# Attention mask and quantised FFN in one kernel: Tanh, its scaling and row maxima by pairs, a first load in halves, and new instruction orders

## The diff under test

`tanhs`, `sigmoids` and `x_absmax` handle two row tiles in one instruction where they took one each; the waits are for the last of the two. The first group of `w_gate` is loaded and summed in two halves, and its sum takes a fifth column. The sequences of all engines are reordered; of them the parts up to about the first `silu` and the last units are shown.

```diff
-        wsum = sb("wsum", [P, 3, 4])
+        wsum = sb("wsum", [P, 3, 5])
...
+            def w_load_half(w, h):
+                sp.dma_start(STAGE[w][:, h * GROUP // 2:(h + 1) * GROUP // 2].rearrange("p (c d) -> p c d", d=D),
+                             w_gate[h * 256:(h + 1) * 256, :].rearrange("(c p) d -> p c d", p=P)).then_inc(s_wh[h], 16)
...
-            w_load(0, w_gate, 0); w_load(0, w_gate, 1); w_load(0, w_gate, 2); c_load(0, 1, 2); c_load(1, 2, 4)
-            w_load(0, w_gate, 3); x_load(0); x_load(1); w_load(1, w_up, 0); w_load(1, w_up, 1); w_load(1, w_up, 2)
...
+            x_load(0); w_load_half(0, 0); w_load_half(0, 1); w_load(0, w_gate, 1); w_load(0, w_gate, 2)
+            w_load(0, w_gate, 3); w_load(1, w_up, 0); c_load(0, 1, 2); w_load(1, w_up, 1); w_load(1, w_up, 2)
+            w_load(1, w_up, 3); w_transpose(0, 0); x_load(1); w_load(2, w_down, 0); w_load(2, w_down, 1)
...
             # TensorE
-            pre(0); pre_g(0); sims(0, 0); sims(0, 1); sims(0, 2); sims(0, 3); pre(1); pre_g(1); w_total(0)
...
-            a_transposes(0, 1); a_transposes(0, 2); a_transposes(0, 3); pre(2); pre_g(2); warm(8, 0); sims(2, 0)
-            warm(8, 1); gate(0); up(0); miss_total(1); sims(2, 1); w_total(2); sims(2, 2); gate(1); sims(2, 3)
...
-            gate(29); up(29); gate(30); up(30); down(11, 0); down(11, 1); gate(31); down(12, 0); down(12, 1)
-            up(31); down(13, 0); down(13, 1); down(14, 0); down(14, 1); down(15, 0); down(15, 1)
+            pre(0); pre_g(0); sims(0, 0); sims(0, 1); sims(0, 2); sims(0, 3); w_total(0); pre(1); pre_g(1)
...
+            a_transposes(0, 1); a_transposes(0, 2); a_transposes(0, 3); pre(2); pre_g(2); warm(8, 0); warm(8, 1)
+            sims(2, 0); gate(0); up(0); w_total(2); miss_total(1); sims(2, 1); gate(1); sims(2, 2); up(1)
...
+            down(9, 1); up(24); gate(25); up(25); gate(26); up(26); gate(27); up(27); down(10, 0); gate(28)
+            up(28); gate(29); up(29); down(10, 1); gate(30); down(11, 0); down(11, 1); gate(31); up(30)
+            down(12, 0); down(12, 1); up(31); down(13, 0); down(13, 1); down(14, 0); down(14, 1); down(15, 0)
...
             def tanhs(a, *js):
-                for j in js:
-                    act.wait_ge(sim_ready, NT * a + j + 1)
-                    if a and j == 0:
-                        act.wait_ge(aT_psum, NT * a)
-                        act.wait_ge(w_ready, NT * a)
-                    A(SIG[:, j, :], ROWS[a % 2][:, j, :], ACT.Tanh, scale=0.5).then_inc(tanh_ready, 1)
+                c = slice(js[0], js[-1] + 1)
+                act.wait_ge(sim_ready, NT * a + js[-1] + 1)
+                if a and js[0] == 0:
+                    act.wait_ge(aT_psum, NT * a)
+                    act.wait_ge(w_ready, NT * a)
+                A(SIG[:, c, :], ROWS[a % 2][:, c, :], ACT.Tanh, scale=0.5).then_inc(tanh_ready, len(js))
...
-            evac_hT(0); evac_GT(0); w_abs(0, 1); sims(0, 0); sims(0, 1); sims(0, 2); sims(0, 3); evac_hT(1)
-            counts(0, 0, 0); counts(0, 0, 1); counts(0, 1, 0); counts(0, 1, 1); counts(0, 2, 0); evac_GT(1)
-            counts(0, 2, 1); sims(1, 0); counts(0, 3, 0); counts(0, 3, 1); tanhs(0, 0); tanhs(0, 1); sims(1, 1)
-            w_abs(1, 0); w_abs(1, 1); sims(1, 2); sims(1, 3); tanhs(0, 2); w_abs(1, 2); tanhs(0, 3); w_abs(1, 3)
-            counts(1, 0, 0); counts(1, 0, 1); counts(1, 1, 0); w_round(1, 0); counts(1, 1, 1); counts(1, 2, 0)
-            w_round(1, 1); w_round(1, 2); counts(1, 2, 1); counts(1, 3, 0); centre(0, 0); x_squares(0, 0)
...
-            w_abs(2, 0); w_round(1, 3); w_abs(2, 1); sims(2, 0); w_abs(2, 2); sims(2, 1); tanhs(1, 3); silu(0)
+            evac_hT(0); evac_GT(0); sims(0, 0); sims(0, 1); sims(0, 2); sims(0, 3); w_abs(0, 1); counts(0, 0, 0)
+            counts(0, 0, 1); counts(0, 1, 0); counts(0, 1, 1); counts(0, 2, 0); counts(0, 2, 1); evac_hT(1)
+            counts(0, 3, 0); evac_GT(1); counts(0, 3, 1); w_abs(1, 0); sims(1, 0); w_abs(1, 1); w_abs(1, 2)
+            w_abs(1, 3); tanhs(0, 0, 1); sims(1, 1); sims(1, 2); tanhs(0, 2, 3); sims(1, 3); w_round(1, 0)
+            w_round(1, 1); counts(1, 0, 0); counts(1, 0, 1); w_round(1, 2); counts(1, 1, 0); counts(1, 1, 1)
+            w_round(1, 3); counts(1, 2, 0); counts(1, 2, 1); centre(0, 0); x_squares(0, 0); centre(0, 1)
...
+            x_squares(0, 3); w_abs(2, 3); evac_GT(2); counts(1, 3, 1); tanhs(1, 0, 1); w_abs(2, 0); w_abs(2, 1)
+            sims(2, 0); w_abs(2, 2); tanhs(1, 2, 3); silu(0); sims(2, 1); w_round(2, 0); silu(1); sims(2, 2)
...
             def x_absmax(a, *js):
-                for j in js:
-                    dve.wait_ge(xc_ready, NT * a + j + 1)
-                    V.tensor_reduce(amx[:, j:j + 1], ROWS[a % 2][:, j, :], AX.X, ALU.max, apply_absolute_value=True)
+                c = slice(js[0], js[-1] + 1)
+                dve.wait_ge(xc_ready, NT * a + js[-1] + 1)
+                V.tensor_reduce(amx[:, c], ROWS[a % 2][:, c, :], AX.X, ALU.max, apply_absolute_value=True)
...
+            def w_abs_half(w, h):
+                dve.wait_ge(s_wh[h], 16)
+                V.tensor_reduce(wsum[:, w, 4 * h:4 * h + 1], STAGE[w][:, h * GROUP // 2:(h + 1) * GROUP // 2], AX.X,
+                                ALU.add, apply_absolute_value=True).then_inc(s_wabs_dve, 1)
...
-            w_abs(0, 0); sim_stats(0, 0, 1); sim_stats(0, 2, 3); w_abs(0, 2); w_abs(0, 3); x_stats(0, 0, 1)
-            w_scale(0); w_quant(0, 0); w_quant(0, 1); w_quant(0, 2); x_stats(0, 2, 3); rank(0, 0); rank(0, 1)
...
+            w_abs_half(0, 0); w_abs_half(0, 1); sim_stats(0, 0, 1); sim_stats(0, 2, 3); x_stats(0, 0, 1)
+            w_abs(0, 2); x_stats(0, 2, 3); w_abs(0, 3); w_scale(0); w_quant(0, 0); w_quant(0, 1); w_quant(0, 2)
...
             def sigmoids(a, *js):
-                for j in js:
-                    pool.wait_ge(tanh_ready, NT * a + j + 1)
-                    G_.tensor_scalar(SIG[:, j, :], SIG[:, j, :], gam[:, 2:3], gam[:, 2:3],
-                                     ALU.mult, ALU.add).then_inc(sig_ready, 1)
+                c = slice(js[0], js[-1] + 1)
+                pool.wait_ge(tanh_ready, NT * a + js[-1] + 1)
+                G_.tensor_scalar(SIG[:, c, :], SIG[:, c, :], gam[:, 2:3], gam[:, 2:3],
+                                 ALU.mult, ALU.add).then_inc(sig_ready, len(js))
```

More of the change, by code:

```diff
@@ L166, in build @@
         s_win = [[sem(f"s_win{w}_{g}") for g in range(4)] for w in range(3)]
+        s_wh = [sem(f"s_wh{h}") for h in range(2)]
         s_const = sem("s_const")
@@ L224, in build @@
         n_act = [sum(len(ABS_ACT[v]) for v in range(w + 1)) for w in range(3)]
-        n_dve = [4 * (w + 1) - n_act[w] for w in range(3)]
+        n_dve = [4 * (w + 1) + 1 - n_act[w] for w in range(3)]
+        N_SUMS = (5, 4, 4)
         W_ORDER = [(0, 1, 2, 3), (0, 1, 2, 3), (0, 1, 2, 3)]
@@ L296, in _ @@
[L296 to L300, removed]
@@ new lines, in _ @@
+            w_load(2, w_down, 2); w_load(2, w_down, 3); c_load(1, 2, 4); w_transpose(0, 1); w_transpose(0, 2)
+            w_transpose(0, 3); w_transpose(1, 0); w_transpose(1, 1); w_transpose(1, 2); xq(0, 0); x_load(2)
+            w_transpose(1, 3); xq(0, 1); xq(0, 2); w_transpose(2, 0); w_transpose(2, 1); xq(0, 3); hT_rows(0)
+            w_transpose(2, 2); w_transpose(2, 3); xq(1, 0); xq(1, 1); hT_rows(1); xq(1, 2); x_load(3); xq(1, 3)
+            hT_rows(2); hT_rows(3); hT_rows(4); xq(2, 0); xq(2, 1); hT_rows(5); xq(2, 2); xq(2, 3); hT_rows(6)
@@ L303, in _ @@
+            hT_rows(7); store(0); store(1); hT_rows(8); hT_rows(9); xq(3, 0); xq(3, 1); xq(3, 2); xq(3, 3)
+            hT_rows(10); store(2); store(3); store(4); store(5); store(6); store(7); hT_rows(11); hT_rows(12)
+            hT_rows(13); store(8); hT_rows(14); hT_last(0); hT_last(1); store(9); store(10); store(11); store(12)
             store(13); store(14); store(15)
@@ L424, in w_total @@
                     pe.wait_ge(x1_ready, NT)
-                nc.tensor.matmul(DN[:, 0:4], onesf[:, :], wsum[:, w, :], start=True, stop=True).then_inc(s_wtot, 1)
+                nc.tensor.matmul(DN[:, 0:N_SUMS[w]], onesf[:, :], wsum[:, w, 0:N_SUMS[w]], start=True,
+                                 stop=True).then_inc(s_wtot, 1)
             pe.wait_ge(s_const, 1)
@@ L440, in _ @@
[L440 to L449, removed]
@@ L450, in _ @@
-            gate(25); up(25); gate(26); up(26); gate(27); down(10, 0); up(27); gate(28); up(28); down(10, 1)
-            gate(29); up(29); gate(30); up(30); down(11, 0); down(11, 1); gate(31); down(12, 0); down(12, 1)
-            up(31); down(13, 0); down(13, 1); down(14, 0); down(14, 1); down(15, 0); down(15, 1)
+            a_transposes(0, 1); a_transposes(0, 2); a_transposes(0, 3); pre(2); pre_g(2); warm(8, 0); warm(8, 1)
+            sims(2, 0); gate(0); up(0); w_total(2); miss_total(1); sims(2, 1); gate(1); sims(2, 2); up(1)
@@ new lines, in _ @@
+            sims(2, 3); gate(2); up(2); gate(3); up(3); a_transposes(1, 0); gate(4); up(4); a_transposes(1, 1)
```

(89 more changed lines are left out.)

50 lines of the change are left out of this document (removed).

## The program it belongs to

```python
sim = jnp.einsum('bhnd,bhmd->bnm', Q, K) / (jnp.sqrt(jnp.float32(d)) * H)
k = max(1, int(n * TOP_K_RATIO))
threshold = jax.lax.top_k(sim, k)[0][:, :, -1:]
sparse_mask = (sim >= threshold).astype(sim.dtype)
A = jax.nn.sigmoid(sim) * sparse_mask
A = (A + jnp.swapaxes(A, -1, -2)) * 0.5
x = x + (1.0 - gamma) * layernorm(x) + gamma * A
xn = layernorm(x)
# bitlinear(x, w): act_quant(rmsnorm(x)) @ weight_quant(w).T
scale_w = 1.0 / jnp.clip(jnp.mean(jnp.abs(w)), EPS)
gate = jax.nn.silu(bitlinear(xn, w_gate))          # F = 2048
x = x + bitlinear(gate * bitlinear(xn, w_up), w_down)
```

## Baseline

| | before |
|---|---|
| median of 3 runs | 272.76 us (272.71 to 273.06) |
| the profiled execution | 272.7 us, span 269.8 us |
| TensorE busy | 215.5 us (80%) |
| VectorE busy | 215.6 us (80%) |
| ScalarE busy | 192.0 us (71%) |
| GpSimd busy | 171.2 us (63%) |

### Profiler output for the unedited kernel

The page is one execution under the profiler, slowest core; times in us unless marked ns, Lnnn a source line. Parts: engine busy times, 40 slices in busy tenths (PEclk is TensorE's granted clock), DMA queues, the critical chain, the costliest instruction groups (busy, mean ns, idle before and its releaser), DMA issues.

```text
span 269.8 us, 3680 instructions
## 1 busy us (share of the span) xinstructions
PE 215.5 (80%) x947; PEld 105.0 (39%) x958; DVE 215.6 (80%) x379; ACT 192.0 (71%) x325; POOL 171.2 (63%) x324
## 2 busy tenths in 40 slices
PE   7744501503986896799999999999999999999985
PEld 7212101402733352343445444444544444444432
DVE  0368987998879998997999899897988787488381
ACT  2488995999999999998988967663619185241420
POOL 2045798885886868788977778886661823408330
PEclk9965755565799999999999999999999999999999
DMA  4999999979849478364104044306096115190675
GB/s 129 392 348 386 388 327 188 420 187 214 151 81 161 78 88 157 69 117 90 31 1 79 2 78 88 88 0 101 10 244 140 39 36 140 19 197 12 125 201 206
DMA packets 78998, 39.18 MB, mean 145 GB/s; under 512 B 67968, under 2 KB 70272, under 8 KB 78464
## 3 DMA queue, kind: packets, MB, share of 16 engines
q1 hardware_dynamic: 78976, 38.94, 58.6%
HBM read 17.96 MB, written 4.19 MB: 82 GB/s over the span
## 4 chain that ended last, share of the span: by engine, by line
PE 31%; ACT 20%; issue 15%; DVE 15%; POOLq 6%; POOL 6%; DMA 4%; DVEq 3%; ACTq 0%
PE U L394 10%; PE DN L413 10%; PE G L380 9%; ACT junk_c L491 6%; ACT S L540 5%; DVE S L741 4%; DMA S<-S 3%; ACT WdT L533 3%; DVE amh L746 2%; DVE m L607 2%; ACT sg L516 2%; ACT junk_x L505 1%; PE TR L413 1%; POOLq L911 1%; POOL X L935 1%
## 5 line engine op out<-in xcount | busy, mean ns | idle before, releaser
L380 PE MATMUL G<-WgT,xqT 128*128 128x512 bf16 x256 | 60.5, 379 | 4.7 <-ACT sg L516 4.6
L516 ACT ACTIVATE sg<-G,gsc 128x1024 f32<-128x1024 f32 x32 | 35.6, 1112 | 40.2 <-PE G L380 36.1
L394 PE MATMUL U<-WuT,xqT 128*128 128x512 bf16 x256 | 60.5, 379 | 1.7 <-DVE S L741 1.2
L491 ACT ACTIVATE junk_c<-rows,srch 128x512 int8<-128x512 f32 (+1 forms) x72 | 51.1, 716 | 5.0 <-POOL srch L904 3.3
L741 DVE TENSOR_TENSOR S<-U,sg 128x1024 f32<-128x1024 f32 x32 | 39.0, 1218 | 14.2 <-PE U L394 11.6
L1000 POOL TENSOR_SCALAR S<-S,qh 128x2048 int16<-128x2048 f32 x15 | 31.1, 2076 | 24.7 <-DVE qh L790 23.0
L413 PE MATMUL DN<-WdT,S 128*128 128x512 bf16 x198 | 45.7, 379 | 0.5
L380 PEld LDWEIGHTS G<-WgT,xqT 128*128 128x128 bf16 x256 | 24.5, 98 | 36.4 <-issue 5.5
L394 PEld LDWEIGHTS U<-WuT,xqT 128*128 128x128 bf16 x256 | 24.5, 98 | 33.7 <-DVE S L741 5.0
L746 DVE TENSOR_REDUCE amh<-S 128x1 f32<-128x2048 f32 x15 | 34.0, 2270 | 0.1
L524 ACT ACTIVATE junk_h<-S 128x2048 int8<-128x2048 f32 x16 | 30.5, 1903 | 3.7 <-DVE S L741 3.6
(11 more groups left out here) (144 smaller groups left out, 376.8 us busy)
## 6 DMA issues: line engine op xcount, KB each, us to landing
S<-in_L_ffn_w_gate SPq DMA_DIRECT2D x4, 1024.0 KB, 9.2
X<-in_x SPq DMA_DIRECT2D x4, 1024.0 KB, 10.5
S<-in_L_ffn_w_up SPq DMA_DIRECT2D x4, 1024.0 KB, 14.7
S<-in_L_ffn_w_down SPq DMA_DIRECT2D x4, 1024.0 KB, 6.4
out<-X SPq DMA_DIRECT2D x16, 256.0 KB, 2.8
C<-in_ctx SPq DMA_DIRECT2D x2, 256.0 KB, 6.7
C<-in_ctx SPq DMA_DIRECT2D x1, 512.0 KB, 11.0
S<-S SPq DMA_TRANSPOSE x17, 4.3
```

Of the source, the lines that this page charges most:

```text
L380: last = nc.tensor.matmul(G[:, c * 512:(c + 1) * 512], xqT[:, t, k, :], WgT[:, 4 * n:4 * n + 4, k, :], start=(k == 0), stop=(k == KD - 1))
L394: last = nc.tensor.matmul(U[:, c * 512:(c + 1) * 512], xqT[:, t, k, :], WuT[:, 4 * n:4 * n + 4, k, :], start=(k == 0), stop=(k == KD - 1))
L491: A(junk_c[:, j, :].bitcast(U8) if r == ROUNDS else junk_c[:, j, :], ROWS[a % 2][:, j, :], ACT.Sign, bias=nthr[:, j:j + 1], accum_out=cs[: ...
L516: A(sg[:, u % 2, :], G[:, :], ACT.Silu, scale=gsc[:, b % 2, t:t + 1]).then_inc(silu_done, 1)
```

## Expected

ScalarE was taken as the limit before about 110 us, TensorE from there. Start 0.5, idle time 1.5 and Tanh pairs 0.5 sum to 2.5 us less, 270.3 us, range 266.5 to 274.5, faster with 0.6.

## Measured

The kernel needs nearly the same time, 0.45% less.

The kernel after takes 271.48 us in the median (270.49 to 272.06), beside 272.76 (271.60 to 273.06) of the kernel before in the same comparison: ratio 0.9955, interval 0.9935 to 0.9974, so 1.28 us or 0.45% less. The interval holds the change clear of 1, though it is small. That is one pair of executions: the spans of before lay between 269.7 and 271.6 us over all comparisons (median 270.25), those of after between 268.6 and 270.0 us (median 269.7). The time outside the span was 1.8 us here and 2.9 us in the profiled execution of before, so their spans, not their own times, are what the traces can explain.

A forecast was written before the change was run, and what follows sets the result against it.

The forecast's parts named there:

- The idle time before batch 1's counts: ScalarE ahead of batch 1's counts: two w_round now stand where it idled; of 3.4 us idle, 1.5 us expected back.
- The first count of the search: Start, ScalarE: similarities copied before summing w_gate, but that group lands later behind x; gain of only 0.5 us.
- the last sum of `w_gate`: Start, ScalarE: this sum begins at 19.71 us when its load lands, and was expected to stay there.
- The Tanh by pairs: ScalarE: a pair saves 0.13 us, the four pairs before the stream's steady part 0.5 us.
- The merged scaling: GpSimd: 0.94 us for each of two before the change; starts later for a pair's first; nothing counted.
- the change pays only as far as ScalarE reaches the first silu earlier: Before about 110 us ScalarE is the limit, so the gain was taken as its earlier first silu; terms sum to 2.5 us.
- holds the same matmuls: TensorE's stream from about 110 us: same matmuls after the change, so little to win in it.
- The way to the other side that was named: New stream order makes TensorE wait on late counts or quantised rows, two or three 2 us waits; 275 us; slower 0.3.
- keeps its two down tiles: End after the last up: its two down tiles were expected to stay, so no gain there.

## Review

### Why the prediction was right about the direction and forecast twice the gain

**The main cause of the measured outcome** is the new front. With the new front alone, and the old order behind it, the kernel took 270.71 us (ratio 0.9965, interval 0.9929 to 1.0000), about as much less as the whole change brings (271.48 us, 0.9955, interval 0.9935 to 0.9974); the interval of the front alone just reaches 1. The front fills the 3.32 us in which ScalarE waited for the first threshold of batch 1, and the first `silu` starts at 76.91 us where it was 80.50. It takes all engines' front: two `w_round` moved into the gap alone made 273.69 us (ratio 1.0046), and there ScalarE waited 1.34 us for their scale and 1.73 us for GpSimd later on.

**The idle time before batch 1's counts**: 1.5 us were expected back, and about 3.1 came (ScalarE's busy time between 16 and 80 us rose from 59.55 to 62.66 us). The mechanism was right, and the term twice as large as forecast.

**The first count of the search**: 0.5 us expected, 0.37 measured at its start. But at the end of the same work ScalarE was only 0.2 us ahead at 41 us (41.08 instead of 41.29), which is what two pairs of Tanh had saved by then, so nothing of the term lived on. The reading that the last sum of `w_gate` stays in its place was wrong too: it began at 20.98 us, behind the row statistics, and not at 19.71.

**The Tanh by pairs**: 0.5 us expected. On ScalarE the four pairs saved 0.4 us by the first `silu`, and none of it is seen at the end: with the pairs split again in the new order the kernel took 270.79 us (ratio 0.9920), not more than 271.48, and the pairs alone in the old order made 273.44 us (1.0033, interval 1.0009 to 1.0056). The merged scaling, for which nothing was counted, has a price there: the pair of Tanh takes 1.05 us where the first tile was out after 0.62, and with the pairs alone GpSimd waited 4.8 us for Tanh over the whole run where it had waited 1.7, and VectorE 4.6 us for the scaled tiles where it had waited 1.3. In the new order GpSimd had no wait for Tanh at all. The Trainium skill ("Perfetto Trace Analysis", section "Optimizing Scalar/DVE Operations") says that grouping helps an engine that is saturated, and that where such an engine isn't, but makes others wait, smaller instructions may let work be done sooner. The trace agrees with the first: 0.4 us saved on ScalarE while it was full. The longer waits with the pairs alone agree with the second.

**The step that failed** is the premise that "the change pays only as far as ScalarE reaches the first silu earlier", taken one to one, because the steady part "holds the same matmuls". The sum was 2.5 us by terms, ScalarE's gain was even larger, 3.6 us at the first `silu` (3.1 to 3.3 at equal work), and the end was 1.28 us earlier in the medians and 0.5 us in the two profiled spans. That the total was not further off is in part luck: a term taken too small met a step that lost most of the gain. The matmuls are the same, but TensorE is not yet the limit right behind the first `silu`: up to some 125 us it waits in turn for ScalarE, VectorE and a transfer. Counted at the same amount of matmul work, TensorE was 5.3 us ahead of the kernel before when it began `gate(7)` at 105.42 us, and 0.1 us when it began `up(8)` at 123.49 us. Between the two stand waits of 1.38 us for a product of VectorE, 1.22 us for a copy of ScalarE and 0.74 us for the quantised rows of batch 1, and `gate(8)`, the first unit of batch 1, which ran 1.60 us longer at the lower clock. In other orders the lead went elsewhere: with the new front and the old order behind it TensorE waited 2.55 us for ScalarE's `silu` as early as `gate(3)`, and 1.0 us of lead was left at the end.

Not every engine had gained as much as ScalarE. The windows from 0 to 110 us, before and then after (columns as in a page's windows: PE, PEld, DVE, ACT, POOL busy):

```profile
0.00:110.00 110.00, 61.77 (x243) 34.44 (x244) 86.35 (x182) 96.46 (x174) 74.05 (x163) 0.78 0.88 231
```

```profile
0.00:110.00 110.00, 64.85 (x260) 35.75 (x260) 86.75 (x180) 99.44 (x175) 73.63 (x165) 0.81 0.83 220
```

By 110 us ScalarE had been busy 2.98 us more than before and TensorE 3.08, VectorE 0.40 us more and GpSimd 0.42 us less. Busy time is not work done, though. The merged scaling spares GpSimd some 2.4 us for the eight tiles done by then, half of the 4.9 us of all sixteen, so it was about 2 us ahead. VectorE spent less time on the same instructions, for instance on the quantising of `w_down`, before and then after:

```profile
L825 DVE TENSOR_SCALAR WdT<-S,ws 128x2048 int16<-128x2048 f32 x4 | 5.9, 1468 | 0.0
```

```profile
L838 DVE TENSOR_SCALAR WdT<-S,ws 128x2048 int16<-128x2048 f32 x4 | 5.1, 1284 | 0.1
```

Counted by the instructions finished, VectorE was 1.1 to 1.4 us ahead at 110 us: one product, one maximum of a hidden tile and one cast more (4.2 us), four row maxima and their scale less (3.1 us). That is still the smallest gain of the four engines, and of the size that reached the end; but it is one comparison, and no run shows that VectorE's gain sets the end.

**The way to the other side that was named** (late quantised rows of a later batch) did happen, at a smaller size: `gate(8)` waited 0.74 us for the rows of batch 1 and then ran 1.60 us longer, and a `down` waited 1.43 us for its hidden rows. Mending the first is not enough. With those rows brought forward `gate(8)` ran 1.46 us earlier, without a wait and at full clock, and the kernel took 271.67 us (0.9969); what that had won was gone 20 us later, with waits for VectorE of 2.3 us behind `gate(8)`. The second cost about as much as it lasted in the profiled execution: TensorE's lead fell from 1.0 us to nothing over it. With the `down` moved behind other work as well the kernel took 271.19 us (0.9944).

**What stays open**: which chain sets the stretch from 120 to 145 us. It is shown that the late rows alone do not. VectorE is not excluded: with the rows forward and 4.0 us of VectorE's maxima left out besides, the kernel took 271.20 us (0.9949), but VectorE lost 2.2 of the 4.0 us again in two masks that ran 4.04 us instead of 1.87, for a reason that no run shows. Whether a later place of that `down` pays stays open too (0.9944 beside 0.9969, overlapping intervals). That the end "keeps its two down tiles" was a misreading without effect: three tiles follow the last `up` in both orders.
